# Second cross attention worked tile by tile, with the masks added to the values, its keys and values computed in the drain of the stage ahead, and the next layer's norms computed inside it

### What is the reference?

```python
def _layernorm(x, axis=-1, eps=1e-05):
    return (x - m) / jnp.sqrt(v + eps)
...
def _L1_xattn_ref(query, key, value, Wq, bq, Wk, bk, Wv, bv, Wo, bo):
    q = (query @ Wq.T + bq).reshape(B, T, H, D).transpose(0, 2, 1, 3)
    k = (key @ Wk.T + bk).reshape(B, S, H, D).transpose(0, 2, 1, 3)
    v = (value @ Wv.T + bv).reshape(B, S, H, D).transpose(0, 2, 1, 3)
    scores = jnp.einsum('bhtd,bhsd->bhts', q, k) / np.sqrt(D)
    scores = scores + jnp.triu(jnp.full((T, S), -jnp.inf, jnp.float32), k=1)[None, None]
    out = jnp.einsum('bhts,bhsd->bhtd', jax.nn.softmax(scores, axis=-1), v)
    return out.transpose(0, 2, 1, 3).reshape(B, T, E) @ Wo.T + bo
...
x = x + _L1_xattn_ref(_layernorm(x, axis=-1), ctx_1024, ctx_1024, ...)
# the sequence layer gets _layernorm(x); its own first steps are
h = _layernorm(x, ln1_g, ln1_b)
h = _rmsnorm(h, rms_in_w)
q = _causal_conv_silu(h @ Wq, conv_q_w)   # and k, v, the gate, from the same h
```

### What was edited?

Stage d is written anew with 8 steps of one tile (2 batches), pipelined over three further steps. The keys and values are computed in the drain of stage abc, by 8 `fill` steps, from context rows that are loaded there; so are the cleared slots of stage f. The keys stay as they are. The queries are written twice, with the odd and with the even groups of 16 rows scaled to zero, and the scores come from matmuls in four tiles of 32 rows. The values stand in two copies, one with the even heads' columns and zeros elsewhere, one with the odd ones, so that two matmuls that accumulate give the output turned, without a transpose. The probabilities are divided by their sums on GpSimd ahead of the transposes. The two layer norms and the RMS norm of stage e are computed per tile inside stage d, with one set of statistics for both layer norms, with the transposes that follow them. Stage e's weights are loaded in stage d. In stage abc some semaphores are merged, and `xt`, `oacc`, `dt` and `gw` lie in the buffers of the new keys and values.

```diff
+            for t, n in ((c.d_wq, "d_wq"), (c.d_wo, "d_wo")):
+                sp.dma_start(t[:, :, :], c.d[n].rearrange("(k p) n -> p k n", p=P)).then_inc(W["loads"], 16)
+            sp.wait_ge(z["qproj"], 4)
+            sp.dma_start(dwk[:, :, :], c.d["d_wk"].rearrange("(k p) n -> p k n", p=P)).then_inc(W["loads"], 16)
+            sp.wait_ge(T["k"], B - 1)
+            sp.dma_start(dwv[:, :, :], c.d["d_wv"].rearrange("(k p) n -> p k n", p=P)).then_inc(W["loads"], 16)
+            sp.wait_ge(T["oproj"], NT)
+            for k in range(KC):
+                sp.dma_start(ot[:, k, :, :], c.d["ctxt"][0:B, k * P:(k + 1) * P, 0:S].rearrange("b p n -> p b n")
+                             ).then_inc(W["loads"], 16)
+            sp.wait_ge(W["loads"], 96)
+            sp.wait_ge(W["cleared"], 32)
...
+            pool.memset(zero[:, :], 0.0).then_inc(W["zero"], 1)
+            pool.wait_ge(W["zero"], 1)
+            for slots in (c.slots_x, c.slots_y):
+                pool.dma_start(slots[0:MAXT * P, :].rearrange("(p a r) d -> p a (r d)", a=MAXT // 3, r=3),
+                               zero[:, :].unsqueeze(1).to_broadcast([P, MAXT // 3, 3 * D])).then_inc(W["cleared"], 16)
+            pool.wait_ge(T["ot"], B)
+            pool.memset(c.dv[:, :, :, :], 0.0).then_inc(W["zero"], 1)
...
+            def fill_out(i):
+                act.wait_ge(W["fill"], i + 1)
+                src = q_banks[i % 2][:, :]
+                if i < 4:
+                    act.activation(c.dk[:, i // 2, (i % 2) * 512:(i % 2 + 1) * 512], src, ACT.Identity,
+                                   bias=c.col("d_bk", i // 2)).then_inc(W["out"], 1)
+                    return
+                if i == 4:
+                    act.wait_ge(W["zero"], 2)
+                at = 2 * (i - 4)
+                for r in range(2):
+                    a = act.activation(
+                        c.dv[:, at:at + 2, r, :].rearrange("p t (a r n) -> p t a r n", r=2, n=HD)[:, :, :, r, :],
+                        src.rearrange("p (t a r n) -> p t a r n", t=2, r=2, n=HD)[:, :, :, r, :], ACT.Copy)
+                a.then_inc(W["out"], 1)
...
+                if t == NT:
+                    for i in range(4):
+                        fill_out(i)
...
+            def fill(i):
+
+                if i < 2:
+                    pe.wait_ge(U["qt"], NT)
+                else:
+                    pe.wait_ge(W["out"], i - 1)
+                if i == 0:
+                    pe.wait_ge(W["loads"], 96)
+                dst = q_banks[i % 2]
+                if i < 4:
+                    k, half = i // 2, slice((i % 2) * 512, (i % 2 + 1) * 512)
+                    for kk in range(KC):
+                        m = pe.matmul(dst[:, :], dwk[:, kk, k * P:(k + 1) * P], dct[:, kk, half], start=(kk == 0), stop=(kk == KC - 1))
+                else:
+                    for a in range(2):
+                        at = (2 * (i - 4) + a) * P
+                        for kk in range(KC):
+                            m = pe.matmul(dst[:, a * D:(a + 1) * D], dct[:, kk, at:at + P], dwv[:, kk, :],
+                                          start=(kk == 0), stop=(kk == KC - 1))
+                m.then_inc(W["fill"], 1)
...
+                if t == NT:
+                    fill(0)
+                    fill(1)
...
                if 0 < t <= NT:
                    attend_scores(t - 1)
+                if t == NT:
+                    fill(2)
+                    fill(3)
...
                if 0 < t <= NT:
                    attend_values(t - 1)
+                if t == NT:
+                    fill(4)
+                    fill(5)
...
+                if t == NT:
+                    fill(6)
+                    fill(7)
...
     with stage_semaphores(nc) as ctx:
+        sb, sem, sems, _ = stage_kit(nc, ctx, "d", banks=False)
+        ps = ctx.enter_context(nc.psum_tensor("d_ps", [P, 4096], F32))
+        bank = [ps[:, i * 512:(i + 1) * 512] for i in range(8)]
+        w = c.w
...
+        xp_bank, m_bank = bank[6], bank[5]
...
 
         @block.sync
         def _(sp):
+            sp.dma_start(cm[:, :], c.d["causalb"]).then_inc(z["causal"], 16)
+            for t, n in ((c.e_wqkv, "e_wqkv"), (c.e_wab, "e_wab"), (c.e_wg, "e_wg"), (c.e_wo, "e_wo"), (c.e_w2, "e_w2")):
                 sp.dma_start(t[:, :, :], c.d[n].rearrange("(k p) n -> p k n", p=P)).then_inc(z["weights"], 16)
+            for t, n in ((c.e_i2, "i2"), (c.e_i2z, "i2z"), (c.e_ones, "ones64")):
+                sp.dma_start(t[:, :], c.d[n]).then_inc(z["weights"], 16)
+            sp.dma_start(c.e_mt[:, :, :], c.d["levels"]).then_inc(z["weights"], 16)
+            sp.wait_ge(z["weights"], 144)
 
         @block.gpsimd
         def _(pool):
+            for i, v in enumerate((1e-5, 1e-10, 1e-6)):
+                pool.memset(eps[:, i:i + 1], v).then_inc(z["eps"], 1)
+            pool.tensor_scalar(sc4[:, :], c.eo[:, :], HD ** -0.5, None, ALU.mult).then_inc(z["half"], 1)
+            pool.wait_ge(z["half"], 1)
+            for k in range(KC):
+                pool.tensor_tensor(bq4[:, k, :], sc4[:, :], c.col("d_bq", k).to_broadcast([P, 2]), ALU.mult
+                                   ).then_inc(z["half"], 1)
+            for t in range(NT):
+                pool.tensor_tensor(c.x[:, t, :], c.x[:, t, :], c.row("d_bo"), ALU.add).then_inc(z["xbo"], 1)
+            for t in range(NT + 2):
+                if t < NT:
+                    for r in range(2):
+                        pool.wait_ge(z["linv"], 2 * t + r + 1)
+                        pv_ = pr[:, t % 2, r, :].rearrange("p (g s) -> p g s", s=S)
+                        pool.tensor_tensor(pv_, pv_, linv[:, t % 2, r, :].unsqueeze(2).to_broadcast([P, 8, S]),
+                                           ALU.mult).then_inc(z["normed"], 1)
+                if t > 1:
+                    u = t - 2
+                    pool.wait_ge(z["rs"], u + 1)
+                    pool.tensor_scalar(c.xl[:, u, :], c.x[:, u, :], w.mv[:, u, 0:1], rs[:, u % 2, 0:1],
+                                       ALU.subtract, ALU.mult).then_inc(z["xl"], 1)
 
         @block.scalar
         def _(act):
+            def x_out(t):
+                act.wait_ge(z["xtp"], t + 1)
+                act.activation(xt[:, t % 2, :, :].rearrange("p k n -> p (k n)"), m_bank[:, 0:256], ACT.Copy).then_inc(z["xt"], 1)
+
+            def queries_out(t):
+                act.wait_ge(z["qproj"], t + 1)
                 for k in range(KC):
+                    for e in range(2):
+                        a = act.activation(qbd[:, t % 2, k, :, e * S:(e + 1) * S],
+                                           m_bank[:, 256 + k * P:256 + (k + 1) * P].rearrange("p (b s) -> p b s", s=S),
+                                           ACT.Identity, scale=sc4[:, e:e + 1], bias=bq4[:, k, e:e + 1])
+                a.then_inc(z["qbd"], 1)
+
+            def weigh(t, r):
+                act.wait_ge(z["shifted"], 2 * t + r + 1)
+                if t > 1:
+                    act.wait_ge(z["tp"], 2 * (t - 2) + r + 1)
+                act.activation(pr[:, t % 2, r, :], sh[:, r, :], ACT.Exp).then_inc(z["probs"], 1)
+
+            def turned(t, r):
+                act.wait_ge(z["tp"], 2 * t + r + 1)
+                if t:
+                    act.wait_ge(z["pv"], t)
+                act.activation(pt[:, r, :, :].rearrange("p a n -> p (a n)"), bank[4], ACT.Copy).then_inc(z["pt"], 1)
+
+            act.wait_ge(z["half"], 3)
+            act.wait_ge(z["eps"], 3)
+            x_out(0)
+            queries_out(0)
+            for t in range(NT + 3):
+                if t + 1 < NT:
+                    x_out(t + 1)
+                if t < NT:
+                    weigh(t, 0)
+                if 0 < t <= NT:
+                    turned(t - 1, 0)
+                if t < NT:
+                    weigh(t, 1)
+                if t + 1 < NT:
+                    queries_out(t + 1)
+                if 0 < t <= NT:
+                    turned(t - 1, 1)
+                if 1 < t < NT + 2:
+                    u = t - 2
+                    act.wait_ge(z["mv"], u + 1)
+                    act.activation(lv[:, u % 2, 0:1], w.mv[:, u, 1:2], ACT.Ln, bias=eps[:, 0:1])
+                    act.activation(lv[:, u % 2, 1:2], w.mv[:, u, 1:2], ACT.Ln, scale=1.0 + 1e-5, bias=eps[:, 1:2]
+                                   ).then_inc(z["lnv"], 1)
+                    act.wait_ge(z["lnv"], u + 1)
+                    if u > 1:
+                        act.wait_ge(z["xl"], u - 1)
+                    act.activation(rs[:, u % 2, :], lv[:, u % 2, :], ACT.Exp, scale=-0.5).then_inc(z["rs"], 1)
+                if t > 2:
+                    u = t - 3
+                    act.wait_ge(z["htp"], u + 1)
+                    act.activation(c.ht[:, :, u * P:(u + 1) * P], m_bank[:, 0:256].rearrange("p (k n) -> p k n", k=KC),
+                                   ACT.Copy).then_inc(z["ht"], 1)
+                if 0 < t <= NT:
+                    u = t - 1
+                    act.wait_ge(z["pv"], u + 1)
```

(234 more changed lines are left out.)

330 lines of the change are left out of this document (85 added, 245 removed).

### What did one profiled run look like?

The page is one execution under the profiler, slowest core; times in us unless marked ns, Lnnn a source line. Parts: engine busy times, 40 slices in busy tenths (PEclk is TensorE's granted clock), DMA queues, the critical chain, the costliest instruction groups (busy, mean ns, idle before and its releaser), DMA issues. The chain is left out here.

```text
span 962.5 us, 17445 instructions
## 1 busy us (share of the span) xinstructions
PE 716.5 (74%) x6918; PEld 530.7 (55%) x6918; DVE 486.5 (51%) x980; ACT 316.2 (33%) x809; POOL 117.1 (12%) x130
## 2 busy tenths in 40 slices
PE   4878877898999985488774298545998675179990
PEld 2556655655666654446543144114998664179980
DVE  5446886563455453273253886778564645101111
ACT  1254543434454541132231255310113322034330
POOL 1011122000000000142020202104000010300003
PEclk9789999999999996596685598658899896589995
DMA  6800000000000000610002000000000006491102
GB/s 185 305 1 2 2 1 2 2 1 2 1 2 1 1 2 1 230 44 22 2 0 90 23 1 0 0 0 2 2 0 2 1 1 238 166 379 40 39 28 93
DMA packets 38320, 45.98 MB, mean 48 GB/s; under 512 B 12240, under 2 KB 33232, under 8 KB 38128
## 3 DMA queue, kind: packets, MB, share of 16 engines
q1 hardware_dynamic: 34032, 35.47, 11.3%
q0 software_dynamic: 2064, 7.74, 2.2%
q10 hardware_dynamic: 2160, 1.89, 0.7%
HBM read 37.35 MB, written 7.73 MB: 47 GB/s over the span
## 5 line engine op out<-in xcount | busy, mean ns | idle before, releaser
L366 ACT ACTIVATE a_pr<-a_bank,a_nms 128x160 f32<-128x160 f32 x128 | 49.2, 392 | 59.2 <-DVE a_nms L671 56.8
L807 PE MATMUL a_bank<-ident,a_pr 128*80 128x128 f32 x256 | 41.5, 289 | 25.7 <-DVE a_pt L647 23.2
L1957 ACT ACTIVATE f_hb<-f_bank,cols 128x128 f32<-128x128 f32 x96 | 35.3, 368 | 56.0 <-PE f_bank L2074 50.8
L807 PEld LDWEIGHTS a_bank<-ident,a_pr 128*80 128x80 f32 x256 | 26.1, 124 | 46.3 <-ACT a_pr L366 31.8
L2074 PE MATMUL f_bank<-f_xts,f_w 128*128 x384 | 50.3, 288 | 0.8 <-DVE f_xts L2027 0.8
L2074 PEld LDWEIGHTS f_bank<-f_xts,f_w 128*128 128x128 f32 x384 | 48.9, 203 | 1.7 <-issue 1.2
L577 DVE TENSOR_REDUCE a_negmx<-a_bank 128x2 f32<-128x320 f32 x64 | 30.4, 474 | 33.4 <-PE a_bank L799 33.4
L647 DVE COPY a_pt<-a_bank 80x512 f32<-80x512 f32 x60 | 40.9, 682 | 10.4 <-PE a_bank L807 9.8
L2084 PE MATMUL f_bank<-f_w,f_hb 128*128 128x256 f32 x192 | 44.0, 382 | 0.0
L2084 PEld LDWEIGHTS f_bank<-f_w,f_hb 128*128 128x128 f32 x192 | 36.1, 193 | 4.5
L1530 ACT ACTIVATE e_xn<-e_ps 128x512 f32<-128x512 f32 x20 | 12.0, 598 | 80.2 <-PE e_ps L1783 80.2
(11 more groups left out here) (355 smaller groups left out, 1609.9 us busy)
## 6 DMA issues: line engine op xcount, KB each, us to landing
f_w<-in_f_w SPq DMA_DIRECT2D x16, 1024.0 KB, 9.4
a_ct<-in_ctxt SPq DMA_DIRECT2D x15, 160.0 KB, 4.5
rows<-in_rows SPq DMA_DIRECT2D x1, 2120.0 KB, 11.0
d_ct<-in_ctxt SPq DMA_DIRECT2D x16, 128.0 KB, 2.7
slots_x<-d_zero POOLq DMA_DIRECT2D x1, 1920.0 KB, 8.9
slots_y<-d_zero POOLq DMA_DIRECT2D x1, 1920.0 KB, 13.9
f_xs<-slots_x ACTq DMA_DIRECT2D x13, 128.0 KB, 2.0
slots_y<-f_yb POOLq DMA_DIRECT2D x12, 128.0 KB, 1.9
```

The costliest lines, as they stand in the source:

```text
L366: i = act.activation(pr[:, p, j, k, :], s_bank[j][:, k * KW:(k + 1) * KW], ACT.Exp, bias=nms[:, p, j, k:k + 1], accum_out=rsum[:, p, 2 * j ...
L807: m = pe.transpose(dst[0:HK, (2 * k + a) * P:(2 * k + a + 1) * P], pr[:, p, j, k, a * HK:(a + 1) * HK], c.ident[:, :])
L1957: act.activation(hb[:, m, :], bank[m % 4][:, 0:P], ACT.Gelu, bias=c.col("f_b1", e * FC + m)).then_inc(z["act"], 1)
```

### What were the times without the change?

| what | value |
|---|---|
| time, median of 3 runs | 963.49 us (961.63 to 964.01) |
| the profiled execution, its time / its span | 964.19 us / 962.5 us |
| PE busy over the span | 716.5 us (74%) |
| DVE busy | 486.5 us (51%) |
| ACT busy | 316.2 us (33%) |
| POOL busy | 117.1 us (12%) |
| first instructions of stage d | 385.57 us |
| first matmul of stage e's input projections | 552.35 us |

### Did it help?

The kernel now needs 8.0% less time.

The changed kernel takes 885.62 us (median of 4 runs, 882.8 to 889.16), against 963.21 us before (median of 4, 961.63 to 964.01). The ratio is 0.9198, with a 95% interval of 0.9162 to 0.9235: 8.0% faster, 77.6 us. The profiled execution took 884.7 us, with a span of 882.7 us.

What follows compares the result with a forecast made beforehand. The prediction took chains between engines, not one engine, to bound the changed stretch. 167.6 - 100 (new stage) - 4 (drain) = 63.6 us saved, and 963.5 - 63.6 = 900 us, range 886 to 915 us.

Steps and rivals of the forecast that it cites:

- The direction and the removed waits: Old 167.6 us stretch: load wait of 12.08 us and nearly all separate norms go; faster by over 0.3%, chance 0.97.
- A third removed item: Old groups of batches: spreading of the keys on GpSimd, 5.58 us per group with TensorE waiting, is removed.
- The drain: End of the stage ahead: keys and values move in, TensorE busy 4.70 of 12.40 us; 4 us charged beyond the gaps.
- The time per tile: New stage: VectorE 7 us, ScalarE about as much, set by both in turn; with handshakes 9.5 us, 76 us for eight.
- Filling and emptying: New stage's pipeline: 6 us to fill, 14 us to drain, 4 us for the barrier and the next stage's start.
- Bound by chains and not by one of the engines: Where the change acts, 384.4 to 552 us: chains between engines bound the kernel, not one engine, over 167.6 us.
- The other side: New stage: clock falls to 0.5, serial chain of 20 us or more per tile, about 984 us; slower, chance 0.02.

### Why was the prediction right in its direction and too high by 14 us?

**The main cause.** The kernel got faster because the second cross attention now keeps several tiles under way at once, so that the waits of one tile's chain are filled with the other tiles' work. With the same instructions in the order of one tile after the other the kernel took 968.97 us, where the changed kernel takes 885.62 us and the kernel before 963.21 us: 20.2 us per tile instead of 8.1 us (56.8 us over seven tiles). With matmuls added that kept TensorE's clock at 1.00, the serial order still took 16.5 us per tile and 941.77 us. So of the 83 us between the two orders, about 56 us are lost overlap alone, and about 27 us are the clock, which is 0.50 in the serial steps (1.2 GHz) and 0.89 on average in the overlapped ones (0.68 to 1.00, the first two lowest). Each serial kernel was timed once, but both differences are above the 13 us which are the most by which runs of one kernel on one chip differed.

**The direction and the removed waits: right.** The prediction took 167.6 us for the stretch from the old stage's entry to the next stage's projections, and said that the load wait of 12 us and the separate norms would go. They went; that stretch was 166.8 us from the stage's first instruction, and is now 83.0 us. The two moved parts can be priced alone: with the norms put back behind the stage the kernel took 911.97 us, 26.4 us more, and with the keys and values put back at its head 901.2 us, 15.6 us more. They don't pay without the overlap: the serial kernel has both and is no faster than the kernel before.

A third removed item was read wrongly, though it is no term of the sum. The prediction has TensorE wait while GpSimd spreads the keys, 5.58 us per group. In the kernel before, TensorE works on the values meanwhile, and its matmuls wait for GpSimd's half of the keys for only 2.5 us in all four groups, as here:

```profile
456.94 1.94 PE L1320 MATMUL d_bank<-d_kbd,d_q 128*64 128x512 f32 x8 [0.68 <-POOL d_kbd L1146]
```

**The drain: right.** For keys and values 4 us were charged beyond the gaps, and the new stage begins 3.9 us later (389.49 against 385.57 us), though they are 14.6 us of matmuls. With them taken out of the drain the stage begins at 384.50 us, so by the traces they cost 3 to 5 us there.

**The time per tile: this step failed.** The prediction took 9.5 us per tile, as about 7 us of VectorE, as much of ScalarE, and handshakes between the two in turn. The eight steps took 64.5 us and not 76, 8.1 us each. The sizes of the engines' work were right (6.7 us of VectorE and 6.5 us of ScalarE in a step at full clock), but they aren't what sets the step. A chain through three engines does: four VectorE operations on the scores, an exponential, four copies of queries and a copy of turned probabilities on ScalarE, then values, masks and scores on TensorE, 7.9 to 8.0 us at full clock. With the norms taken out of the step, VectorE fell to 4.5 us and ScalarE to 4.6 us, and the step at full clock stayed at 7.9 us. With the four query copies moved behind the other copy, two steps took 6.60 us, until that order held the values back in later steps; that kernel took 890.32 us in all. The handshakes inside that chain are few, and adding 2.5 us of them to an engine's busy time counted waits which the overlap hides. This term is 11.5 us of the 17 us by which the stage was over-estimated.

**Filling and emptying: 3.5 and 3 us too high, 1 us too low.** Filling took 7.1 us instead of 6, emptying 10.5 us instead of 14, and the way from the last copy to the next stage's first matmul 1.0 us instead of 4: the next stage finds its input and its weights ready, and its first matmul waits for the barrier alone. That is 100 - 83 = 17 us in all. The forecast saving of 63.6 us becomes 63.6 + 17 - 0.8 = 79.8 us with the old stretch at its true 166.8 us, which is the difference of the two profiled spans; the medians differ by 77.6 us, 14 us more than was forecast.

**"Bound by chains and not by one of the engines": only half right.** In the old groups TensorE was busy for 96.25 of 119 us, with its clock at 0.76, so it had little room left. The new steps hold 48.3 us of TensorE in 64.5 us at 0.89, with keys and values (14.6 us) done in the drain. By these numbers the old work would not have fitted a step of 8 us: 96.25 us are 12 us per tile. That is worked out and not shown, as no run puts the old work into the new order. That less work alone is not enough is shown, by the serial run.

**The other side.** The feared case was a serial chain of 20 us or more per tile at half clock, with 984 us. The serial run is just that case, 20.2 us at 0.50, and took 968.97 us. With the same instructions in the changed order, a tile takes 8.1 us.

On the clock, the Trainium skill says in "TensorE: Matmul & The Clock Gate", section "What's actually happening", that the throttled state is the default and that activity releases it. The traces agree: the serial steps ran at 0.50, and the same steps with added matmuls at 1.00. On moving the norms, "Perfetto Trace Analysis" of the Trainium skill, section "Optimization Strategy", says that a kernel whose bounding engine changes over time may gain by interleaving those regimes. This case agrees: the old groups had TensorE busy for 96.25 of 119 us and the norms behind them VectorE for 26.73 of 31 us, and with the norms put back behind the stage the kernel takes 26.4 us more.

### What carries over to other kernels?

Where every engine of a stage is idle for a good part of each step, write down the chain of one tile and the chain from one step to the next in program order; the second one gives the time per step of a software pipeline (7.9 us here) as long as it is longer than the busiest engine's own work per step (6.7 us). Work placed inside such a step cost nothing here while it stayed off that chain (the norms, 26 us elsewhere). But where two engines share a PSUM bank, a new order on one of them can hold the other one up. The overlapped order paid twice here: it hid waits (56 us), and it kept TensorE's clock up (27 us).

### What was not expected of the hardware?

- The same instructions had TensorE busy for 11.6 us per tile at a granted clock of 0.50 and for 6.1 us at 1.00. Adding 17 matmuls without use to each tile shortened the serial kernel from 968.97 to 941.77 us.
- A pause of 2.17 us in TensorE's work, where the two full-clock steps before it had none of 1 us, came with a fall of the clock from 1.00 to 0.75 and lower for the following steps. In the changed kernel a pause of 1.6 us stands in each of the steps four to seven, three of which stay at 1.00 and one of which has 0.81. With the norms taken out of the stage, one step had a pause of 2.09 us and stayed at 1.00. What makes the clock fall stays open; no run varied the length of a pause alone.
